# Attention with a dense P.V result: two heads in each 32-row strip, softmax sums by matmuls with ones

### Which function is being tuned?

```python
x = x + tanh(g_xattn[0]) * L0_xattn(layernorm(x), ctx, ctx, ...)   # causal, with bv and bo
x = x + tanh(g_ffn[0]) * L0_ffn(layernorm(x), ...)
x = x + tanh(g_xattn[1]) * L1_xattn(layernorm(x), ctx, ctx, lens, ...)   # keys masked by length
x = x + tanh(g_ffn[1]) * L1_ffn(layernorm(x), ...)

def L1_xattn(query, key, value, valid_len, W_q, W_k, W_v, W_o):   # H = 16, hd = 16
    scores = einsum('bhqd,bkhd->bhqk', q, k) / sqrt(hd)
    scores = where(kmask, scores, NEG)
    attn = softmax(scores, axis=-1)
    out = einsum('bhqk,bkhd->bqhd', attn, v).reshape(B, S, D)
    return out @ W_o.T
```

### What does the change do?

The v of head pairs is laid out so that two heads share a strip of 32 rows: each head's 16 columns are followed by 16 zeros, and the 32-column window starts at the head or 16 columns ahead of it, so that one head of a pair fills the upper half and the other the lower half, and both accumulate in the same PSUM rows. The sums are formed by a second set of matmuls of the same probabilities with a window of ones and zeros, into the other 256 columns of the same bank; they arrive on the same rows as the P.V result. Picking, copying, spreading and turning the sums is dropped. VectorE inverts the sums straight from PSUM in blocks of 128 by 128 and multiplies the P.V half of the bank with them. The output projection has two groups of 128 rows in place of four. The order of heads in the rows of the output weights follows.

```diff
-        v_ones = pair("v_ones", [P, TC, H, VW])
...
@@ -427,9 +415,11 @@
         @block.vector
         def _(dve):
             for n in range(2):
-                nc.vector.memset(v_ones[n][:], 1.0).then_inc(consts_ready, 1)
+                nc.vector.memset(v_pad[n][:], 0.0).then_inc(consts_ready, 1)
 
                 nc.vector.memset(k_stack[n][STACK:P, :, :], 1.0).then_inc(consts_ready, 1)
+            for at, value in ((0, 0.0), (PAD, 1.0), (PAD + HD, 0.0)):
+                nc.vector.memset(ones_pad[:, at:at + HD], value).then_inc(consts_ready, 1)
             dve.wait_ge(consts_ready, N_READY)
             dve.wait_ge(consts_loaded, 16 * N_CONSTS)
...
-            dve.wait_ge(wo_cleared, 2)
             dve.wait_ge(w_loaded, 64)
             for c in range(KC):
-                last = nc.vector.tensor_copy(wo_rows[:, c, :, 0:HD], w_rows[:, 3, c, :].rearrange("p (h w) -> p h w", w=HD))
+                for m in range(KC):
+                    src = w_rows[:, 3, c, m * P:(m + 1) * P].rearrange("p (half n d) -> p half n d", half=2, d=HD)
+                    for half in range(2):
+                        last = nc.vector.tensor_copy(wo_rows[:, c, m, :, half, :], src[:, half])
             last.then_inc(wo_spread, 1)
...
             def step(i):
-                if i.has(-1):
-
-                    b, p = i.at(-1), i.par(-1)
-                    dve.wait_ge(den_picked, b + 1)
-                    nc.vector.reciprocal(den_recip[:].rearrange("p c h -> p (c h)"), stage[1][:, 0:TC * H]).then_inc(recip_done, 1)
                 if i.has(2):
                     evac_k(i)
-                def divide():
-                    b, p = i.at(-1), i.par(-1)
+
+                def invert_dens(d, m, part):
+                    b = i.at(d)
+                    cols = slice(part * P, part * P + P)
+                    dve.wait_ge(pv_done, b * GROUPS + (m + 1) * 2)
+                    nc.vector.reciprocal(den_recip[:, m, cols], pv[m][:, S + part * P:S + part * P + P]).then_inc(recip_done, 1)
+
+                def divide(d, m):
+                    b, p = i.at(d), i.par(d)
                     need(dve, o_done, b - 1)
-                    for n in range(GROUPS // PER_BANK):
-                        gs = slice(n * PER_BANK, (n + 1) * PER_BANK)
-                        dve.wait_ge(recip_spread, b * (GROUPS // PER_BANK) + n + 1)
-                        nc.vector.tensor_tensor(heads_t[p][:, gs, :].rearrange("p g s -> p (g s)"), mixed[:, gs, :].rearrange("p g s -> p (g s)"),
-                                                pv[n][:], ALU.mult).then_inc(heads_t_ready, 1)
+                    dve.wait_ge(recip_done, (b * KC + m + 1) * TC)
+                    nc.vector.tensor_tensor(heads_t[p][:, m, :], pv[m][:, 0:S], den_recip[:, m, :], ALU.mult).then_inc(heads_t_ready, 1)
...
                     need(dve, pv_done, (b - 1) * GROUPS)
-                    out = v_ones[p][:].rearrange("p c h w -> p (c h) w")[:, :, 0:HD]
+                    out = v_pad[p][:, PAD:].rearrange("p (n w) -> p n w", w=VW)[:, :, 0:HD]
                     src = stage[1][:].rearrange("p (n w) -> p n w", w=HD)
                     if causal:
...
                 between = {}
                 if i.has(-1):
-                    between |= {2: divide, 5: update_x}
+                    between |= {0: lambda: invert_dens(-1, 1, 0), 1: lambda: invert_dens(-1, 1, 1), 2: lambda: divide(-1, 1), 5: update_x}
                 if i.has(1):
                     between |= {7: evac_v}
+                if i.has(0):
+                    between |= {14: lambda: invert_dens(0, 0, 0), 15: lambda: (invert_dens(0, 0, 1), divide(0, 0))}
                 if i.has(4):
...
-            def copy_mixed(i, n):
-                b = i.at(0)
-                act.wait_ge(pv_done, b * GROUPS + (n + 1) * PER_BANK)
-                need(act, heads_t_ready, (b - 1) * (GROUPS // PER_BANK) + n + 1)
-                nc.scalar.activation(mixed[:, n * PER_BANK:(n + 1) * PER_BANK, :].rearrange("p g s -> p (g s)"),
-                                     pv[n][:], ACT.Copy).then_inc(mixed_ready, 1)
...
-                if i.has(-1):
-                    b = i.at(-1)
-                    act.wait_ge(recip_done, b + 1)
-                    need(act, recip_spread, b * (GROUPS // PER_BANK))
-                    nc.scalar.activation(strip_recip[:].rearrange("p c h w -> p (c h) w"),
-                                         den_recip[:].rearrange("p c h -> p (c h)").unsqueeze(2).to_broadcast((P, TC * H, VW)),
-                                         ACT.Copy).then_inc(recip_copied, 1)
 
                 between = {}
-                if i.has(0):
-                    between |= {12: lambda: copy_mixed(i, 0), 15: lambda: copy_mixed(i, 1)}
...
@@ -706,27 +679,6 @@
                             last = nc.tensor.matmul(bank[:, c * D:(c + 1) * D], cols[x][:, kc, c * P:(c + 1) * P], w_t[w][:, n, kc, :],
                                                     start=(kc == 0 and (w, x) == TERMS[0]), stop=(kc == KC - 1 and (w, x) == TERMS[-1]))
                 last.then_inc(done, 1)
-
-            def pick_dens(i):
-
-                pe.wait_ge(mixed_ready, i.at(-1) * 2 + 2)
-                for c in range(TC):
-                    for g in range(GROUPS):
-                        at = c * H + g * GH
-                        last = nc.tensor.matmul(stage[1][:, at:at + GH], mixed[:, g, c * P:(c + 1) * P], den_rows[:], start=True, stop=True)
-                last.then_inc(den_picked, 1)
-
-            def spread_recips(i):
-
-                pe.wait_ge(recip_copied, i.at(-1) + 1)
-                for g in range(GROUPS):
-                    for c in range(TC):
-                        at = g % PER_BANK * S + c * P
-                        last = nc.tensor.matmul(pv[g // PER_BANK][:, at:at + P],
-                                                strip_recip[:, c, g * GH:(g + 1) * GH, :].rearrange("p h w -> p (h w)"),
-                                                keep.ident[:], start=True, stop=True)
-                    if g % PER_BANK == PER_BANK - 1:
-                        last.then_inc(recip_spread, 1)
 
             def front(i):
...
                     project_t(stage[0], 1, ctx_t[p], k_done)
-                if i.has(-1):
-                    need(pe, max_t_ready, i.upto(0))
-                    need(pe, v_ready, i.upto(0))
-                    need(pe, x_updated, i.at(-1))
-                    pick_dens(i)
 
             def project_heads(i):
+                need(pe, max_t_ready, i.upto(0))
+                need(pe, v_ready, i.upto(0))
+                need(pe, x_updated, i.at(-1))
                 pe.wait_ge(heads_t_ready, i.at(-1) * 2 + 2)
                 for c in range(TC):
-                    for g in range(GROUPS):
-                        last = nc.tensor.matmul(stage[1][:, c * D:(c + 1) * D], heads_t[i.par(-1)][:, g, c * P:(c + 1) * P], wo_t[:, g, :],
-                                                start=(g == 0), stop=(g == GROUPS - 1))
+                    for m in range(KC):
+                        last = nc.tensor.matmul(stage[1][:, c * D:(c + 1) * D], heads_t[i.par(-1)][:, m, c * P:(c + 1) * P], wo_t[:, m, :],
+                                                start=(m == 0), stop=(m == KC - 1))
                 last.then_inc(o_done, 1)
 
             def project_v(i):
...
                     pe.wait_ge(v_ready, b + 1)
-                if g % PER_BANK == 0:
-                    need(pe, heads_t_ready, (b - 1) * 2 + g // PER_BANK + 1)
-                bank, at = pv[g // PER_BANK], g % PER_BANK * S
-                for t in range(TC):
-
-                    first, col = (t * P, t * S) if causal else (0, t * S)
-                    for n in range(GH):
-                        h = g * GH + n
-                        last = nc.tensor.matmul(bank[n * VW:(n + 1) * VW, at + first:at + S], v_ones[p][:, t, h, :],
-                                                probs[h % NP][:, col:col + S - first], start=(t == 0), stop=(t == TC - 1),
-                                                tile_position=(0, n * VW))
+                if g % 2 == 0:
+                    need(pe, heads_t_ready, (b - 1) * 2 + g // 2 + 1)
+                bank, half = pv[g // 2], g % 2
+                own = PAD * (1 - half)
+                for what in range(2):
+                    for t in range(TC):
+
+                        first, col = (t * P, t * S) if causal else (0, t * S)
+                        for n in range(GH):
+                            h = g * GH + n
+                            at = own + (t * H + h) * VW
+                            rows = v_pad[p][:, at:at + VW] if what == 0 else ones_pad[:, own:own + VW]
+                            last = nc.tensor.matmul(bank[n * VW:(n + 1) * VW, what * S + first:what * S + S], rows,
+                                                    probs[h % NP][:, col:col + S - first], start=(half == 0 and what == 0 and t == 0),
```

(31 more changed lines are left out.)

### What did one profiled run look like?

How to read it: one execution, slowest core, us unless ns; L and a number is a source line. 1 busy time by engine, 2 the same in 40 slices (tenths; PEclk the granted TensorE clock), 3 DMA queues, 4 the chain that set the end, 5 groups by cost and what they waited for, 6 DMA issues and landing times. The chain is left out here.

```text
span 2283.1 us, 42887 instructions
## 1 busy us (share of the span) xinstructions
PE 1726.4 (76%) x13667; PEld 1464.7 (64%) x13668; DVE 1157.5 (51%) x3147; ACT 736.6 (32%) x1397; POOL 726.0 (32%) x626
## 2 busy tenths in 40 slices
PE   3788888888677477745887887888563889887887
PEld 3677777777466355534565666665442888886887
DVE  3554454444166333334545545543265666667664
ACT  2343343443266111101444434444232222222221
POOL 4121111110077555552111111110276633334332
PEclk9898898898798699985889989998756899998989
DMA  4322332331222365643323223221522233323322
GB/s 115 96 84 78 95 89 74 88 82 47 68 84 102 103 109 108 109 94 99 94 84 100 77 79 101 73 64 41 190 83 72 67 72 78 73 69 69 74 34 39
DMA packets 166672, 191.72 MB, mean 84 GB/s; under 512 B 15442, under 2 KB 146868, under 8 KB 166324
## 3 DMA queue, kind: packets, MB, share of 16 engines
q1 hardware_dynamic: 135092, 149.69, 22.6%
q0 software_dynamic: 28416, 40.03, 9.7%
q10 hardware_dynamic: 3072, 0.79, 0.2%
HBM read 113.73 MB, written 75.67 MB: 83 GB/s over the span
## 5 line engine op out<-in xcount | busy, mean ns | idle before, releaser
L653 ACT ACTIVATE a_probs<-a_scores_t 128x384 f32<-128x384 f32 (+1 forms) x512 | 269.6, 545 | 427.6 <-PE a_scores_t L814 222.7
L1760 ACT ACTIVATE e_hidden<-e_h,t_up_bias 128x256 f32<-128x256 f32 x348 | 146.0, 470 | 557.6 <-PE e_h L1794 557.5
L557 DVE TENSOR_REDUCE a_row_max<-a_scores 128x2 f32<-128x512 f32 x256 | 170.9, 687 | 168.3 <-PE a_scores L799 166.7
L1809 PE MATMUL e_y_bank<-e_down_hi,e_hidden_hi 128*128 128x256 f32 x544 | 165.3, 304 | 67.2 <-DVE e_hidden_lo L1716 66.7
L1685 POOL DMA_INDIRECT out_rows<-e_y,e_token x68 | 113.2, 1664 | 308.5 <-DVE e_y L1743 289.0
L419 POOL TENSOR_TENSOR a_rest<-a_qk,a_parts 128x1024 f32<-128x1024 f32 x32 | 68.0, 2124 | 434.0 <-ACT a_parts L590 434.0
L554 DVE TENSOR_REDUCE a_row_max<-a_scores 128x1 f32<-128x128 f32 x256 | 73.2, 286 | 196.5 <-PE a_scores L796 195.3
L1809 PE MATMUL e_y_bank<-e_down_hi,e_hidden_lo 128*128 128x256 f32 x544 | 160.4, 295 | 0.0
L1809 PE MATMUL e_y_bank<-e_down_lo,e_hidden_hi 128*128 128x256 f32 x544 | 160.0, 294 | 0.0
L1794 PE MATMUL e_h<-e_xs_hi,e_up_hi 128*128 128x256 f32 x544 | 155.7, 286 | 2.1 <-DVE e_xs_lo L1706 2.0
L1809 PEld LDWEIGHTS e_y_bank<-e_down_hi,e_hidden_hi 128*128 128x128 f32 x544 | 111.3, 205 | 70.9 <-DVE e_hidden_lo L1716 70.7
(11 more groups left out here) (263 smaller groups left out, 4694.6 us busy)
## 6 DMA issues: line engine op xcount, KB each, us to landing
parts_dram<-a_parts SPq DMA_DIRECT2D x32, 768.0 KB, 4.1
e_xs_rows<-routed_rows_dram SPq DMA_DIRECT2D x76, 258.0 KB, 3.0
a_q_stack<-parts_dram SPq DMA_DIRECT2D x64, 192.0 KB
a_k_stack<-parts_dram SPq DMA_DIRECT2D x64, 192.0 KB
a_ctx_rows<-in_ctx SPq DMA_DIRECT2D x32, 256.0 KB, 11.1
a_q_stack<-parts_dram SPq DMA_DIRECT2D x64, 128.0 KB
a_k_stack<-parts_dram SPq DMA_DIRECT2D x64, 128.0 KB
t_up<-in_L_ffn_W SPq DMA_DIRECT2D x8, 1024.0 KB, 5.2
```

The costliest lines, as they stand in the source:

```text
L557: nc.vector.reduce_max(row_max[:, :, h], bank[:].rearrange("p (c t) -> p c t", c=TC), AX_X).then_inc(maxed, 1)
L653: nc.scalar.activation(probs[h % NP][:, 0:width], scores_t[h % 2][:, 0:width], ACT.Exp).then_inc(probs_ready, 1)
L1760: nc.scalar.activation(hidden[:, fc, :], h_bank[g][:, at:at + TS], act_func, bias=routed.up_bias[:, bass.ds(e * FC + fc, 1)]).then_inc(hid ...
L1809: last = nc.tensor.matmul(y_bank[:, c * D:(c + 1) * D], x[:, fc, c * P:(c + 1) * P], w[:, fc, :], start=(fc == 0 and term == 0), stop=(fc ...
```

### What were the times without the change?

| what | value |
|---|---|
| time, median of 3 (lowest, highest) | 2302.52 us (2302.42, 2305.07) |
| span of the profiled execution | 2283.1 us |
| TensorE busy | 1726.4 us (76%) |
| VectorE busy | 1157.5 us (51%) |
| ScalarE busy | 736.6 us (32%) |
| GpSimd busy | 726.0 us (32%) |
| P.V matmuls, both layers | 123.4 us, 2048 records |
| output projection of attention, both layers | 122.9 us, 512 records |

### What was predicted before the run?

TensorE was taken to set the pace, broken by waits. Per batch -1.7 us (layer 1) and -2.3 us (layer 0, rounded from -2.6), 64 us over 16 batches each, 68 us with tail and setup: 2235 us, range 2190 to 2285.

### What happened to the run time?

New time over old: 0.9757, so faster.

The kernel after takes 2244.78 us (median of 4, 2242.04 to 2249.28) against 2302.47 us before: 0.9757 of the time, 95% interval 0.9739 to 0.9775, 57.7 us less. The prediction was 2235 us.

A forecast was written before the change was run, and what follows sets the result against it.

The forecast's parts named there:

- half of the output projection: TensorE's projection per batch: half its matmuls dropped, so half of 3.72 us, about 1.8 us saved.
- wait for the divided heads: TensorE's wait ahead of the output projection: 0.55 us per batch, forecast to go.
- swallowed wait for the row maximum: TensorE's 0.86 us wait per batch, forecast to be swallowed by the extra time of the added P.V matmuls.
- the transfer wait: Waiting for transfers in each batch: cuts and stack transfers start sooner, about 1 us less, a guess.
- the picking matmuls: 1.84 us ahead of the transfer wait at each batch's head: dropping them only lengthens that wait, counted as zero.
- the spreading matmuls: 3.62 us per batch on TensorE at a low clock: worth about 1.8 us if the slow stretch keeps its length.
- the added P.V matmuls: Twice the matmuls in each of four P.V groups: about 4.3 us more per batch in layer 1, 3.4 in layer 0.
- tail and setup: Start and end of the two layers: shorter, giving a few us beyond the 64 us, 68 us in all.
- The other side: VectorE's reciprocals delay row maxima and their transfer 1 to 2 us per batch, low clock swallows the rest: 2325 us; slower 0.11.

### Why was the prediction right in its sum, and wrong in several of its terms?

In what follows a step is the work on one batch in one attention layer (16 batches, two layers, 32 steps), the low clock is a granted clock of half (1.2 of 2.4 GHz), and a price is the time that a piece cost when it alone was added to the kernel after.

**The main cause.** TensorE, whose order of work sets the length of a step, has two pieces less in each step and one more, and the end of each layer is shorter. Gone are the eight matmuls that spread the reciprocals over the rows: with eight such matmuls put back alone at their old place, the kernel took 2297.68 us, 52.9 us more. Gone is half of the output projection: with the projection done twice it took 2304.63 us, 59.9 us more. Added is a second set of P.V matmuls: with the matmuls for the sums issued once more it took 2337.13 us, 92.4 us more. These three leave 20 us of the 57.7 us gained. The rest lies in waits. At the end of each layer nothing hides the chain over ScalarE and VectorE that turned the sums into factors; without it the two ends gave about 20 us, the shorter last projection included. Inside the steps TensorE's wait for the divided heads is gone, 15.5 us in all, and the stretch up to the first transposed scores is 0.52 us shorter in each. All this adds up to about 70 us, more than was measured: the prices were taken one at a time in the kernel after, each with its own low-clock time, the ends and the waits are read from traces and were not tried, and all are good to some 5 us. By layer, the loop of layer 0 became 38.5 us shorter and that of layer 1 14.3 us, of which 10 us in each are its end.

**A sum that came out right in part by luck.** The prediction was 2235 us and the time 2244.78 us. Two pairs of errors of 15 to 31 us cancelled: the P.V matmuls were priced 31 us too high and the swallowed wait for the row maximum 28 us, the transfer wait 15 us too high and the ends of the layers about 16 us too low. It also rounded layer 0's 2.6 us per step down to 2.3 us without a reason. By layer it forecast 37 us for the steps of layer 0 and 27 us for those of layer 1, which the loops missed in layer 1 (14.3 us with the end of the layer).

**Right: the picking matmuls are worth next to nothing.** The prediction counted zero for them, as they stood ahead of a wait for the transfer of the row maxima. Put back alone, they gave 2250.62 us, ratio 0.977 (0.9733 to 0.9808) to the kernel before, against 0.9757 (0.9739 to 0.9775) for the kernel after: not told apart, and under 6 us for pieces of 1.84 us in each of 32 steps. The wait went from about 4.4 to 2.7 us.

**Right in the mean, with a false premise: the spreading matmuls.** They took 3.62 us in each step at the low clock, and the prediction priced them at 1.8 us, taking the stretch of low clock to keep its length. Over 32 steps they cost 52.9 / 32 = 1.65 us. But the stretch did not keep its length. Without them, layer 0's loop spent 89 us at the low clock, with them put back 119 us, and they cost it 37.0 us; layer 1's loop spent 124 us without them and 103 us with them, and they cost it only 13.8 us, since without them the projection moved into the slow stretch (3.23 us for half the matmuls, against 1.89 us with the spreading put back).

**Right: half of the output projection, and the wait for the divided heads.** Predicted 1.8 us per step; doing the projection twice in the kernel after cost 59.9 / 32 = 1.87 us. The projection itself became only 1.58 us shorter in layer 0 (3.72 to 2.14 us) and 0.61 us in layer 1 (3.72 to 3.11 us), since in layer 1 it now lies mostly at the low clock. TensorE's wait for VectorE's product, 0.55 us in a step and 15.5 us over the two loops, was not seen again in the steps; it stands once at the end of each layer, 2.51 us long.

**Wrong in size: the added P.V matmuls.** The prediction took 1.07 us (layer 1) and 0.86 us (layer 0) per group of four heads from the merged rows of the timeline, 123 us in all. One more set cost 92.4 us. A merged row reaches to the end of its last matmul, and the next instruction starts before that. Layer 1 before, a group and what follows it:

```profile
1436.42 1.07 PE L834 MATMUL a_pv<-a_probs,a_v_ones 128*32 128x256 f32 x16
1437.43 0.39 PE L799 MATMUL a_scores<-a_k_stack,a_q_stack 98*128 98x256 bf16 x2
```

A group took 1.01 us from its start to the next instruction before. In the kernel after, a group with its sums takes 1.87 us (1377.70 to 1379.57), so the second set adds 0.86 us; from the first set's start to the second's (1378.59) it is 0.89 us. In layer 0 the same reading gives 0.79 and 1.44 us, so 0.65 us. Four groups in 16 steps of each layer make 97 us of this. The Trainium skill, "TensorE: Matmul & The Clock Gate", treats a single matmul's latency and the spacing of matmuls in a stream apart, in its sections "Single matmul latency" and "Back-to-back issue gap", and says that the spacing is what matters for sustained throughput. The trace agrees for a set of matmuls, with 1.07 us for the row and 0.89 us from start to start.

**Wrong: the wait for the row maximum was not swallowed.** The prediction took 0.86 us off in each step, 28 us in all. The wait stayed at 0.86 us in layer 1, in the kernel after as with one more set of matmuls for the sums. Nor was there so much of it: before the change it stood 12 times in each layer, not 16 times, and was shorter in layer 0, so that all waits for row maxima in the two loops came to 17.5 us before, 17.9 us after and 18.5 us with one more set. The likely reason, read from the order of the work and not tried, is that the P.V matmuls also stand ahead of scores that VectorE reduces, so that they delay TensorE and VectorE alike. This error and the one before it nearly cancelled, 28 against 31 us.

**Wrong in size: the transfer wait and the tails.** The part of the step from the transposition of the maxima to the first transposed scores became 0.52 us shorter in both layers (7.73 to 7.21 and 7.89 to 7.37 us), not the 1 us that the prediction gave as a guess. In return the ends of the two layers gave more than the 4 us counted for tail and setup. The end of the last batch, layer 1, before and then after:

```profile
1601.00 1.07 PE L834 MATMUL a_pv<-a_probs,a_v_ones 128*32 128x256 f32 x16 [0.93 <-ACT a_probs L653]
1602.88 2.02 PE L716 MATMUL a_stage<-a_den_rows,a_mixed 128*128 128x4 f32 x16 [0.81 <-ACT a_mixed L612]
1606.44 3.78 PE L725 MATMUL a_pv<-ident,a_strip_recip 128*128 128x128 f32 x16 [1.54 <-ACT a_strip_recip L635]
1611.00 5.58 PE L761 MATMUL a_stage<-a_wo_t,a_heads_t 128*128 128x256 f32 x16 [0.78 <-DVE a_heads_t L506]
```

```profile
1567.90 1.05 PE L788 MATMUL a_pv<-a_probs,a_ones_pad 128*32 128x256 f32 x16
1571.46 2.40 PE L711 MATMUL a_stage<-a_wo_t,a_heads_t 128*128 128x256 f32 x8 [2.51 <-DVE a_heads_t L498]
```

From the end of the last P.V matmul (1602.07, 1568.95) to the end of the projection (1616.58, 1573.86) it was 14.5 us before and is 4.9 us after; layer 0 gives 14.7 and 4.5 us. That is about 20 us in all. Some 3 to 4 us of it in each layer are the last projection itself, 5.58 and now 2.40 us here; the rest is the chain of picking, copying and spreading, with its waits.

**The other side did not come.** The prediction feared that VectorE's reciprocals (estimated 0.9 us, measured 0.947 us, four per step) would delay the row maxima and their transfer by 1 to 2 us per batch. With a copy of 0.28 us in their place the steps changed by +0.2 us in layer 0 and -0.4 us in layer 1, and the two loops became 2.6 and 8.8 us shorter, in one profile: by it the reciprocals cost at most some 11 us in all. The last part of the row maxima is written by 1384.17 us, and TensorE takes it up at 1384.85 us, so there were 0.7 us to spare in this step:

```profile
1383.98 0.19 DVE L565 TENSOR_TENSOR a_max_parts<-a_max_rest,a_max_parts 128x32 bf16<-128x32 f32 x1
```

**Left open.** Why the change took the time at the low clock from 119 to 89 us in layer 0 but from 116 to 124 us in layer 1 was not tried. At half of that time, an estimate, it is up to 19 of the 24 us by which the gains of the two loops differ. The worth of the chain over ScalarE and VectorE was not tried either, and is read from the traces alone. Nor was it found which part of the transfer of the maxima takes the time from 1385.84 us, where the first is issued, to 1392.00 us.

### What carries over to other kernels?

Price a piece of TensorE's work by the distance between starts, not by the length of its merged row, and best by a pair of like pieces: here the row was 1.07 us, the distance to the next instruction 1.01 us, and what a second set added 0.86 us. Ask of each wait behind it whether its releaser is delayed by the same piece. Work dropped ahead of a wait for a transfer was worth next to nothing here, and work dropped behind it at the low clock was worth what the slow stretch then covered instead: 37.0 us in one loop and 13.8 us in the other, for the same eight matmuls per step. Count the end of a pipeline by itself: a chain over three engines (TensorE, ScalarE, VectorE) that is mostly hidden in the loop stands open once per layer, and it and the halved last projection gave 10 us each time.

### What was not expected of the hardware?

The granted clock stands at half behind the wait for the transfer, in the steps of both loops. In one step of layer 1 TensorE stood idle for 4.40 us until 1392.00 us. The clock was still full from 1390.70 to 1391.70 us, and its mean of 0.62 over the next microsecond puts the fall near 1391.94 us, as work came back. In the kernel before TensorE had stood idle for only 1.99 us, behind the picking matmuls, and its scores took 0.61 us behind the wait, against 0.39 us at the full clock; with such matmuls put back into the kernel after it stood idle for 2.71 us, and the scores behind still took 0.58 us. Filling the wait with 3.6 us of matmuls, whose result nobody reads, took the time at the low clock from 213 to 49 us in the two loops and the kernel from 2244.78 to 2216.5 us: more work, less time. Whether the idle time counts or the amount of work in the wait is not shown, since the filling changed both.

The Trainium skill, "TensorE: Matmul & The Clock Gate", section "HAM oscillation — how this bites in real kernels", tells of a loop that goes back to half the clock in every pass, because each pass waits for a transfer, and prices it at half of the time spent slow. The trace agrees that the clock falls at the wait and stays up when the wait is filled. As an estimate by that price, 164 us less at the low clock would be worth 82 us; the two loops became 31 us shorter (493.8 to 483.1 and 516.8 to 496.3 us), and the measurement decides. A part of what was given back went into waits for VectorE's row maxima, 36.6 us over the two loops against 17.9 us before the filling, one of them 0.77 us long ahead of the projection, where there was none.
